# Second expert layer: the two state-space recurrences cut into pieces of 512 columns inside the expert loop, with their gating and half of the gate products

### What is the reference?

```python
def _L1_attn_ref(x, w_norm, W_in, W_dt, b_dt, W_out):
    h = x * rsqrt(mean(x * x) + EPS) * w_norm
    uv = einsum('bkd,ed->bke', h, W_in)
    u, z = uv[..., :INNER], uv[..., INNER:]          # INNER = 256
    u = silu(u)
    lam = sigmoid(einsum('bki,ji->bkj', u, W_dt) + b_dt)
    def step(s, inp):
        lam_t, u_t = inp
        s = lam_t * s + (1.0 - lam_t) * u_t
        return (s, s)
    ...
    s = s * silu(z)
    y = einsum('bki,di->bkd', s, W_out)
    return x + y

def _L1_ffn_ref(x, Wr, br, W1, W3, W2, gamma, beta):
    # top 2 of 16 experts by softmax(x @ Wr + br), weights w
    for ei in range(16):
        h = silu(xf @ W1[ei]) * (xf @ W3[ei])
        y = layernorm(h @ W2[ei]) * gamma[ei] + beta[ei]
        out = out + combine[:, ei:ei + 1] * y

x = x + s * silu(_L1_ffn_ref(...))
```

### Which lines change?

Half of the gate products (j = 1, Z4 to Z7) move on TensorE into the loop, behind tiles 0 to 3, together with their silu on ScalarE; they all use PSUM bank 4 in turn. The two recurrences move on VectorE into the loop: for each chunk c two multiplications (`lower`) and two scans (`recur`) of 512 columns, one piece at a tile, at tiles 0, 1, 3, 4, 6, 7, ... 21, 22; a scan takes its start from the last column of the chunk before. Gating stands at tiles 24, 27, 30, 33 (j = 0) and 25, 28, 31, 34 (j = 1), the states' output products at tiles 26, 29, 32, 35, and their addition on VectorE (`take_states`) one tile later each.

```diff
--- before.py
+++ after.py
@@ -80,6 +80,11 @@
 W_RING = 4
 TURNS = [(2,), (3,), (4, 5), *((n + 3,) if n + 3 < NT else () for n in range(3, NT))]
 PICK = 32
+
+SCANS = [3 * step // 2 for step in range(4 * C)]
+GATED = [[24 + 3 * c + j for c in range(C)] for j in range(2)]
+STATES = [n + 1 for n in GATED[1]]
+TAKEN = [n + 1 for n in STATES]
 
 
 class Chain:
@@ -457,6 +462,10 @@
 
             return PS[:, bank_of(SECOND_BANK.n(step, c)), :]
 
+        def gate_bank(i):
+
+            return second_bank("Z", i) if i < C else PS[:, S1B, :]
+
         def load_queries(eng, h, landed):
 
             for g in range(2):
@@ -988,11 +997,12 @@
                     act.wait_ge(second_mm, n)
                     nc.scalar.activation(lam[j][:, c * CH:(c + 1) * CH], second_bank("M", j * C + c), ACT.Sigmoid,
                                          bias=col("b_dt", j)).then_inc(second_act, 1)
-            for i in range(2 * C):
-                n = SECOND_MM.n("Z", i)
-                act.wait_ge(second_mm, n)
-                nc.scalar.activation(z_all[:, i, :], second_bank("Z", i), ACT.Silu).then_inc(second_act, 1)
-
+            def gate_part(i):
+                act.wait_ge(second_mm, SECOND_MM.n("Z", i))
+                nc.scalar.activation(z_all[:, i, :], gate_bank(i), ACT.Silu).then_inc(second_act, 1)
+
+            for i in range(C):
+                gate_part(i)
 
             def copy_slots(n):
                 act.wait_ge(xt_mm, n + 1)
@@ -1017,6 +1027,8 @@
             for n in range(NT):
                 if n + 1 < NT:
                     gate_slots(n + 1)
+                if n < C:
+                    gate_part(C + n)
                 for turned in TURNS[n]:
                     copy_slots(turned)
                 for i, group in enumerate(GROUPS):
@@ -1423,11 +1435,19 @@
                 ch.step(v.tensor_scalar(te[:, :], te[:, :], float(E1 - 1), None, ALU.min))
                 v.tensor_copy(te_i[:, :], te[0:1, :]).then_inc(te_set, 1)
 
-            def recur(j):
+            def lower(j, c):
+                at = slice(c * CH, (c + 1) * CH)
                 dve.wait_ge(second_mm, SECOND_MM.n("M", 2 * C - 1))
-                dve.wait_ge(second_act, SECOND_ACT.n("M", j * C + C - 1))
-                ch.step(v.scalar_tensor_tensor(u[j][:, :], lam[j][:, :], 1.0, u[j][:, :], ALU.subtract, ALU.mult))
-                v.tensor_tensor_scan(lam[j][:, :], lam[j][:, :], u[j][:, :], 0.0, ALU.mult, ALU.subtract)\
+                dve.wait_ge(second_act, SECOND_ACT.n("M", j * C + c))
+                ch.did(v.scalar_tensor_tensor(u[j][:, at], lam[j][:, at], 1.0, u[j][:, at], ALU.subtract, ALU.mult))
+
+            def recur(j, c):
+                at = slice(c * CH, (c + 1) * CH)
+                ch.settle()
+                if c > 0:
+                    dve.wait_ge(lam_scan, 2 * (c - 1) + j + 1)
+                carried = lam[j][:, c * CH - 1:c * CH] if c > 0 else 0.0
+                v.tensor_tensor_scan(lam[j][:, at], lam[j][:, at], u[j][:, at], carried, ALU.mult, ALU.subtract)\
                     .then_inc(lam_scan, 1)
 
             def place_tokens():
@@ -1444,15 +1464,12 @@
 
             name_experts()
             place_tokens()
-            recur(0)
-            recur(1)
-
-            def gate_states(c):
-                dve.wait_ge(lam_scan, 2)
-                for j in range(2):
-                    dve.wait_ge(second_act, SECOND_ACT.n("Z", j * C + c))
-                    v.tensor_tensor(lam[j][:, c * CH:(c + 1) * CH], lam[j][:, c * CH:(c + 1) * CH], z_all[:, j * C + c, :],
-                                    ALU.mult).then_inc(gated, 1)
+
+            def gate_states(j, c):
+                dve.wait_ge(lam_scan, 2 * C)
+                dve.wait_ge(second_act, SECOND_ACT.n("Z", j * C + c))
+                v.tensor_tensor(lam[j][:, c * CH:(c + 1) * CH], lam[j][:, c * CH:(c + 1) * CH], z_all[:, j * C + c, :],
+                                ALU.mult).then_inc(gated, 1)
 
             def take_states(c):
                 dve.wait_ge(second_mm, SECOND_MM.n("Y", c))
@@ -1475,6 +1492,8 @@
                 dve.wait_ge(yt_mm, n + 1)
                 if n >= RING:
                     dve.wait_ge(y_out, 16 * (n - RING + 1))
+                else:
+                    dve.wait_ge(second_mm, SECOND_MM.n("Z", C + n // TC))
                 y = PS[:, YB + n % 2, 0:P]
                 ch.step(v.bn_stats(y_st[:, r, :], y))
                 ch.step(v.bn_aggr(y_mom[:, r, :], y_st[:, r, :]))
@@ -1505,15 +1524,19 @@
             dve.wait_ge(gains_in, 32)
             multiply(0)
             for n in range(NT):
-                if 3 <= n < 3 + C:
-                    take_states(n - 3)
+                if n in TAKEN:
+                    take_states(TAKEN.index(n))
                 if n + 1 < NT:
                     multiply(n + 1)
                 if n > 0:
                     take_output(n - 1)
-                if n < C:
-                    gate_states(n)
-                if n == 3 + C:
+                if n in SCANS:
+                    c, step = divmod(SCANS.index(n), 4)
+                    (lower if step < 2 else recur)(step % 2, c)
+                for j in range(2):
+                    if n in GATED[j]:
+                        gate_states(j, GATED[j].index(n))
+                if n == TAKEN[-1] + 1:
                     dve.wait_ge(second_dve, SECOND_DVE.n("Y"))
                     dve.nop().then_inc(s_gated, C)
                 for i, group in enumerate(GROUPS):
@@ -1961,16 +1984,17 @@
                     if i == C - 1:
                         pe.wait_ge(second_dve, SECOND_DVE.n("K"))
                     fill_second("M", i, mms)
-            for j in range(2):
-                for c in range(C):
-                    i = j * C + c
-                    pe.wait_ge(second_act, SECOND_ACT.n("M", min(i + 1, 2 * C - 1)))
-                    if i == 2 * C - 1:
-                        pe.wait_ge(second_dve, SECOND_DVE.n("R"))
-                    fill_second("Z", i, from_h(2 + j, c))
+            def gate_part(i):
+                from_h(2 + i // C, i % C)(gate_bank(i)).then_inc(second_mm, 1)
+
+            for i in range(C):
+                pe.wait_ge(second_act, SECOND_ACT.n("M", i + 1))
+                gate_part(i)
             def states_out(c):
                 pe.wait_ge(gated, 2 * (c + 1))
-                if c > 0:
+                if c == 0:
+                    pe.wait_ge(second_act, SECOND_ACT.total)
+                else:
                     pe.wait_ge(second_dve, SECOND_DVE.n("Y", c - 1))
                 for i in range(TC):
                     at = slice((c * TC + i) * P, (c * TC + i + 1) * P)
@@ -2011,7 +2035,8 @@
                                    start=(f == 0), stop=(f == F1 // P - 1))
                 mm.then_inc(yt_mm, 1)
 
-            pe.wait_ge(second_act, SECOND_ACT.total)
+            pe.wait_ge(second_act, SECOND_ACT.n("Z", C - 1))
+            pe.wait_ge(second_dve, SECOND_DVE.n("R"))
             pe.wait_ge(te_set, 1)
             pe.wait_ge(wall_in, 32)
             turn_slots(0)
@@ -2022,8 +2047,12 @@
                     hidden_slots(n + 1)
                 if n > 0:
                     outputs(n - 1)
-                if 2 <= n < 2 + C:
-                    states_out(n - 2)
+                if n < C:
+                    if n > 0:
+                        pe.wait_ge(second_act, SECOND_ACT.n("Z", C + n - 1))
+                    gate_part(C + n)
+                if n in STATES:
+                    states_out(STATES.index(n))
                 for turned in TURNS[n]:
                     turn_slots(turned)
             outputs(NT - 1)
```

### What does the profiler show before the change?

The page is one execution under the profiler, slowest core; times in us unless marked ns, Lnnn a source line. Parts: engine busy times, 40 slices in busy tenths (PEclk is TensorE's granted clock), DMA queues, the critical chain, the costliest instruction groups (busy, mean ns, idle before and its releaser), DMA issues.

```text
span 1144.4 us, 23357 instructions
## 1 busy us (share of the span) xinstructions
PE 1068.1 (93%) x8385; PEld 460.0 (40%) x8385; DVE 895.1 (78%) x1413; ACT 813.9 (71%) x1484; POOL 337.9 (30%) x790
## 2 busy tenths in 40 slices
PE   5979999999999999999999999999999969999990
PEld 2412222222222222222222445444444444899990
DVE  3589999999999999999999755333335879656565
ACT  2669999999999999999999754333335665155553
POOL 1376663223432223322232110000000002456762
PEclk9879999999999999999999999999999979899995
DMA  3312222012111121200101115100000002467854
GB/s 117 139 41 62 63 73 51 26 40 63 35 38 30 31 63 35 47 26 17 49 22 32 58 52 230 37 10 19 18 18 9 19 19 78 132 203 233 238 186 126
DMA packets 61446, 79.73 MB, mean 70 GB/s; under 512 B 28610, under 2 KB 39850, under 8 KB 60818
## 3 DMA queue, kind: packets, MB, share of 16 engines
q1 hardware_dynamic: 48370, 62.56, 18.2%
q0 software_dynamic: 10208, 13.45, 4.7%
q10 hardware_dynamic: 2758, 2.28, 0.7%
HBM read 60.83 MB, written 17.37 MB: 68 GB/s over the span
## 4 chain that ended last, share of the span: by engine, by line
PE 83%; ACT 7%; DVE 3%; issue 2%; DMA 2%; POOL 1%; SPq 0%; ACTq 0%; DVEq 0%; POOLq 0%
PE PS L1669 23%; PE PS L1652 13%; PE PS L1806 10%; PE PS L1796 9%; PE PS L1637 8%; PE PS L1999 8%; PE PS L2009 3%; ACT xn L847 1%; ACT ctx_sb L847 1%; ACT xnT L847 1%; ACT o_sum L854 1%; DVE mx L1112 1%; PE PS L1565 1%; PE PS L1955 1%; PE PS L1571 1%
## 5 line engine op out<-in xcount | busy, mean ns | idle before, releaser
L1112 DVE TENSOR_REDUCE mx<-PS 128x1 f32<-128x1024 f32 x512 | 584.8, 1210 | 4.7 <-PE PS L1637 4.6
L1637 PE MATMUL PS<-big 56*128 56x512 bf16 x1024 | 201.8, 382 | 9.7 <-DVE mx L1112 9.3
L1652 PE MATMUL PS<-big 59*128 59x512 bf16 x1024 | 208.8, 390 | 0.0
L847 ACT ACTIVATE ctx_sb<-PS 128x512 f32<-128x512 f32 x344 | 184.2, 597 | 14.4 <-PE PS L1652 5.6
L847 ACT ACTIVATE xnT<-PS 128x512 f32<-128x512 f32 x340 | 182.1, 597 | 13.4 <-PE PS L1652 4.5
L847 ACT ACTIVATE xn<-PS 128x512 f32<-128x512 f32 x340 | 182.1, 597 | 12.1 <-PE PS L1652 3.1
L1242 DVE TENSOR_TENSOR ctx_sb<-big,PS 128x512 f32<-128x512 f32 x128 | 87.8, 687 | 115.5 <-PE PS L1806 70.4
L899 ACT ACTIVATE big<-PS,col_sb 128x512 f32<-128x512 f32 x128 | 87.7, 686 | 123.2 <-PE PS L1796 114.2
L668 POOL TENSOR_SCALAR m_top<-mx 128x1 f32<-128x1 f32 x256 | 71.8, 285 | 346.7 <-DVE mx L1112 346.5
L733 POOL DMA_INDIRECT late<-xn_dram,gate_p x47 | 54.6, 1162 | 313.8 <-DVE gate_p L1443 273.1
L1652 PEld LDWEIGHTS PS<-big 59*128 59x128 bf16 x1024 | 55.4, 93 | 211.3 <-ACT ctx_sb L847 60.9
(11 more groups left out here) (252 smaller groups left out, 1065.5 us busy)
## 6 DMA issues: line engine op xcount, KB each, us to landing
big<-in_w_in SPq DMA_DIRECT2D x47, 512.0 KB, 4.3
o_dram<-o_sum SPq DMA_DIRECT2D x32, 256.0 KB, 2.0
big<-parts_dram POOLq DMA_DIRECT2D x42, 128.0 KB, 4.6
w_bufs<-in_w SPq DMA_DIRECT2D x16, 256.0 KB, 2.6
big<-in_w_out SPq DMA_DIRECT2D x2, 2048.0 KB, 10.2
w_bufs<-o_dram SPq DMA_DIRECT2D x24, 128.0 KB, 2.7
big<-parts_dram SPq DMA_DIRECT2D x62, 48.0 KB
big<-m_dram SPq DMA_DIRECT2D x128, 3.0 KB
```

What stands on the lines that cost most here:

```text
L847: nc.scalar.activation(probs[i % SLOTS][:, r, :], PS[:, SB + n % SLOTS, :], ACT.Exp, scale=DH ** -0.5).then_inc(exp_done, 1)
L1112: v.tensor_reduce(mx[:, b % 2, 2 * u + half:2 * u + half + 1], PS[:, MB + 2 * half:MB + 2 * half + 2, :].rearrange("p b n -> p (b n)"), AX ...
L1637: mm = pe.matmul(PS[:, MB + 2 * half + k, :], q_all[rows_of, h, t * P:(t + 1) * P], k_all[rows_of, h, half * CH:(half + 1) * CH], start=Tr ...
L1652: pe.matmul(PS[:, SB + n % SLOTS, :], k_all[rows_of, h, at:at + P], q_all[rows_of, h, qc * CH:(qc + 1) * CH], start=True, stop=True).then_ ...
```

### How fast was the old version?

| | |
|---|---|
| median of 3 runs | 1143.44 us (1142.39 to 1145.37) |
| profiled execution | 1146.17 us, span 1144.4 us |
| TensorE busy (PE) | 1068.1 us, 93% |
| VectorE busy (DVE) | 895.1 us, 78% |
| ScalarE busy (ACT) | 813.9 us, 71% |
| GpSimd busy (POOL) | 337.9 us, 30% |
| mean granted TensorE clock | 0.967 of full speed |

### Did it help?

The edit cost 0.78% of the run time.

The changed kernel takes 1153.48 us (median of 5 runs, 1151.63 to 1155.06) beside 1142.66 us of the kernel before (5 runs of the same sessions, 1141.77 to 1145.37). The medians are 10.8 us apart; the ratio is 1.0078, 95% interval 1.0059 to 1.0098: slower by about 0.8%, or 9 us. The profiled execution took 1151.67 us, its span is 1149.9 us.

A forecast was written before the change was run, and what follows sets the result against it. The prediction took TensorE to bound the expert loop and summed -2.5 + 3.5 + 0.8 + 1.0 = +2.8 us, from 1143.4 to about 1146.2 us, range 1141.0 to 1151.5.

The forecast's parts named there:

- first tile lands sooner: Ahead of the expert loop: with the recurrences gone, the first gathered tile lands 1.6 us sooner, 2.5 us with its transfer.
- four gate products inside the loop: TensorE, between loop tiles: products that filled the wait for the first tile now cost their full length, +3.5 us.
- copies behind their activations: ScalarE, early loop: the moved gate products' activations come ahead of copies that tiles 2 to 4 wait for, +0.8 us.
- 1 us of new waits: In the loop: GpSimd slowed beside VectorE's pieces, together with late multiplications on VectorE, +1.0 us.
- better case: Loop start: gather lands at 967.5, no 1.5 us pause, clock holds, pieces hidden: about 1140 us; faster by over 0.3%: 0.10.
- false suspect: GpSimd in the loop: gather 1.31 instead of 0.94 us beside gating, only about 1.2 us slack per four tiles.

### Why was the prediction wrong?

The prediction was 1146.2 us, 1141.0 to 1151.5 us, with 0.41 for slower by over 0.3%. Measured: 1153.5 us, ratio 1.0078 (1.0059 to 1.0098). The stretch from the first gather to the last two output products is 155.1 us after and 146.9 us in a second trace of the kernel before, in which the clock did not fall. These 8.3 us stand against the +2.8 us of the forecast. They come apart as follows, each term read from those two traces:

| term | predicted, us | measured, us | how |
|---|---|---|---|
| first tile lands sooner | -2.5 | -1.45 | gather to tile 0: 7.91 before, 6.46 after |
| four gate products inside the loop | +3.5 | +3.44 | 4 x 0.86 |
| copies behind their activations | +0.8 | +0.8 | rest of tiles 0 to 5 |
| lower clock at tile 0 | 0 | +1.4 | hidden products 3.45 instead of 2.02 |
| TensorE waits for late work of VectorE | +1.0 | +4.1 | rest of tiles 5 to 46 |

The executions as a whole differ by more by their medians (10.8 us) and by less between these two traces (6.1 us, as the kernel before reached its first gather 2.1 us later in that trace).

**The main cause.** TensorE bounds the loop, so what the change put between its tiles was lost in full: 3.4 us of gate products that had run inside a wait, and 4.1 us of waits for VectorE, 7.5 of the 8.3 us. The earlier first tile gave back 1.45 us, which the lower clock at tile 0 (1.4 us) used up. With all gate products back ahead of the loop the ratio fell to 1.0029 (1.0010 to 1.0048) and the stretch to 150.8 us; with the output products of the states one tile later it was 1.0048 (1.0026 to 1.0070, which overlaps the interval of the changed kernel, but the two waits were gone from the trace); with both, and two of the scans moved by one tile, the kernel took 1144.1 us beside 1144.5 us of the kernel before (ratio 0.9995, 0.9977 to 1.0012), although all the recurrences still ran inside the loop.

**The step that failed: "1 us of new waits".** It was four times that. The prediction looked for them at GpSimd and at late multiplications of VectorE, and gave no time to the place where the change puts a producer close to its consumer: the second half of the gating stands on VectorE behind tiles 25, 28, 31 and 34, its reader on TensorE one tile later. VectorE reaches the gating of tile 31 late, because the end of a group of tiles stands just ahead of it (two table loads of 1.28 us on ScalarE, then a finish of 1.3 us on VectorE), and ends it at 1080.1 us, while TensorE is through with its output products at 1078.7 us. The states' products start 1.6 us later than they could there and 0.9 us later at tile 35. Moving them one tile down took both waits away and 2.4 us off the stretch. Another 1.2 us are two waits of 0.6 us, where a scan of 1.27 us and the finish of a group fall into one tile. These are late multiplications, as the prediction named them and about as long; they went when the two scans were moved. The remaining half microsecond of the 4.1 us is spread over single places.

**The clock was left out of the sum.** The prediction spoke of the clock only for the better case. The trace it was read from showed tiles 0 and 1 at the lower level already, and was taken for the rule; in the second trace of the same kernel, with a pause of 1.1 us, they run at 2.4 GHz. The change made the pause 4.1 us: 3.4 us of products left it, the tile was there only 1.5 us sooner, and another 1.1 us is that in this trace TensorE ran that much further ahead of the gather than in the second trace of before. Tile 0 then ran at 1.2 GHz for most of its 3.45 us. That the pause causes it was shown by filling it with 3.4 us of extra products: tile 0 took 2.02 us again. The better case of the prediction, a tile at 967.5 us and no pause, was far off: the first transposition started at 970.6 us. By the Trainium skill, "TensorE: Matmul & The Clock Gate", section "HAM oscillation — how this bites in real kernels", a TensorE that stands still for long enough in a wait for a DMA falls back to the lower clock and starts its next products cold. The trace agrees: behind the 4.13 us wait for the gathered tile the granted clock was 0.66 from 970 to 975 us.

**Right in kind, too large: the earlier tile.** The first tile was forecast 2.5 us sooner and came 1.45 us sooner after its gather. The gather instruction took 1.10 us instead of 2.51 us once the recurrences were out of its way, 1.4 us where 1.6 us were expected. From its end to the first transposition it was 4.6 us after and 4.7 us before, so the transfer, for which the prediction had added 0.9 us, gave nothing in this pair of traces. In others it was 3.8 to 5.1 us, and why is not known. By the Trainium skill, "GPSIMD Engine Reference", section "Specifications", GpSimd shares its SBUF interface with VectorE and contends with VectorE instructions that have two SBUF inputs; the trace agrees, since the scan and the multiplication ahead of it both have two, and the instruction beside them took 2.51 us instead of 1.10 us.

**Right: what was moved costs its full length.** The gate products had filled a wait for the first tile. Moved, they left the wait empty and reappeared between tiles.

**GpSimd was a false suspect.** Its instructions grew from 0.97 to 1.44 us in places, yet while gathers were left to do it still waited 1.1 us or more for TensorE ahead of each batch of scatters, and TensorE waited for no gather after the first.

Left open: why executions of the changed kernel vary from 1151.6 to 1155.1 us. The two shortest had a mean granted clock of 0.971 and the three longer ones 0.968, so it goes with TensorE's clock, but only one of them was traced and where in the kernel the others lost it is not known.

### What carries over to other kernels?

Work that ran inside a wait of the bounding engine was free here; moved between that engine's own pieces it cost its full length. When a side task is cut into pieces behind single tiles, the pieces on the other engine may cost nothing (here 15.6 us of VectorE, eight multiplications of 0.68 us and eight scans of 1.27 us), but look at the distance of each consumer from its producer (here one tile more took the waits away), and keep the pieces away from tiles in which that engine already has periodic work. Before a trace is taken as the start of a sum, compare the time of the profiled execution with the median: here it was about 3 us off, and 2.7 us were slower products in one place with a lower granted clock.

### What did the runs show of the hardware?

After pauses of TensorE of 0.7 and 1.1 us ahead of the loop the hidden products of tile 0 took 2.0 us and the granted clock was at full from 960 to 980 us; after pauses of 1.5, 3.3, 4.1 and 4.7 us they took 3.0 to 3.8 us. With 3.4 us of the 4.1 us pause filled by products that nobody reads they took 2.0 us again. GpSimd's first three gather instructions took 2.5, 4.0 and 1.9 us beside operations of VectorE over 2048 columns, and 1.1, 1.0 and 0.95 us without them.
